# Recurrent mixer with top-2 experts: scores of four heads at once, a transposed input and another order on every engine

## The chip, the cores and the metric

The kernel runs on one core of a Trainium2 chip, as one launch. The metric is the device time of that launch in microseconds; of several runs the median is taken. All data are fp32.

## The reference

The input is 32 sequences of 256 tokens with 128 channels. Each sequence goes through a recurrent mixer, is added to its input and layer-normalised; each token then goes through one shared and 2 of 16 routed experts, and is normalised again. Cut to what matters here:

```python
delta = shifted - h                                  # shifted: the token before
x0 = tanh((h + delta * x_proj_mu) @ xl_w1.T) @ xl_w2.T + xl_b2
x1 = tanh(x0).reshape(B, T, 5, R)
mus = einsum('btnr,hnr->btnh', x1, x_out_w) + x_bias # five mixes: r, w, k, v, g
r = (h + delta * r_mu) @ r_w.T                       # k, v, g alike
w = tanh((h + delta * w_mu) @ w_w1.T) @ w_w2.T + w_b
wd = exp(-exp(w))
def step(S, xs):                                     # per head, 16 x 32 state
    o_t = r_t @ S + sum(r_t * bonus * k_t) * v_t
    S = S * w_t[..., None] + k_t[..., None] * v_t[..., None, :]
o = (groupnorm(o) * gn_weight + gn_bias) * silu(g) @ o_w.T
x = layernorm(x + o)                                 # then router, top 2, experts
logits = x_flat @ router_w + expert_bias
```

## The kernel before

The work goes in 16 units of two sequences (512 tokens). Every engine has a list of its own, `body`, written out by hand; `pipeline` runs it for one iteration after the other, and `at(d, op)` calls `op` for unit i+d. So several units are under way at once, each engine takes its list strictly in order, and the engines meet only at semaphores: `done(eng, name, u)` waits until `name` of unit u is finished, `before(eng, name, u)` until that of an earlier unit is, so that a buffer may be overwritten.

A unit has three parts.

**Part a** makes r, k, v, the decay and the gate. SyncE loads 512 tokens, token by token (`load_h`, L232). TensorE transposes them (`a_turn`, L319), ScalarE copies the result to `hT` (`a_hT`, L610), VectorE makes `delta` (L977) and the lerp (`a_lerp`, L981). `a_adapt0` and `a_adapt1` (L326, L331) make the five mixes' inputs, `a_mix_w_r`, `a_mix_k_v` and `a_mix_g` the mixes, in two banks of PSUM, `P0` and `P1`. VectorE multiplies each by `delta` (`a_mul`, L987) and adds `hT`: for w, r and k itself (`a_add`, L999), for v and g that is done on GpSimd (`a_add`, L865). The projections follow (`a_r`, `a_w`, `a_k`, `a_v`, `a_g`).

**Part b** does the recurrence in chunks of 32 tokens. Scores within a chunk are put together in five levels (`b_level`, L390): level 0 gives pairs of neighbours, level j the scores between the left and the right half of blocks of 2^(j+1) tokens. Between levels GpSimd multiplies decays into K and R (`b_step`, L869: one product for the totals, one for the left halves of K, L882, one for the right halves of R, L884), and VectorE copies what is valid of each level from PSUM into `pair` under a mask (`b_pair`, L1007). The heads are kept apart by masking R: two copies of it, for even and odd heads, so that a group of 32 partitions holds two heads:

```python
for g in range(GROUPS):                       # 4 groups of 32 partitions
    p = slice(32 * g, 32 * g + 32)
    last = mm(psL[32 * c4:32 * c4 + 32, g, c2 * 2 * L:(c2 + 1) * 2 * L].rearrange("p (a t) -> p a t", t=L),
              Ks[p, t], Rs[p, :, t], start=True, stop=True, tile_position=(32 * g, 32 * c4))
```

With 8 chunks that is 32 products per level. Then K is transposed (`b_k_tok`), each chunk's state made (`b_kv`, copied from PSUM by ScalarE, L708), the states chained by a scan over 512 elements (`b_state`, L1024), and the output summed (`b_o`, L430: 16 products for the scores within chunks, L437, and 56 for the states, L445).

**Part c** normalises (GpSimd takes the power -1/2 of 16 variances in `c_o_rstd`, L895), gates, multiplies by `o_w` (`c_attn`), adds the input and normalises, makes the logits (`c_logits`, L467), picks two experts (`c_top`, L1105, with `top_gap` at L1116), finds each token's place (`c_place`, L473 and L1131; `c_slots`, L1166) and scatters the rows to memory, eight indirect DMAs from GpSimd's queue (`c_scatter`, L909). The shared expert runs alongside (`f_up`, L490, four times, and `f_down`, L501).

After the 16 units the routed experts run over tiles of 256 rows, then both results of a token are added and normalised (`e_` and `f_` functions). The lists of TensorE, ScalarE, GpSimd and VectorE stand at L509, L767, L923 and L1197; SyncE's order (`load_h`, a weight load, `load_res`, `write_pad`) at L250.

Of the kernel before, what the change touches and what calls it, by code (L numbers as in the profile page):

```python
# [6 lines left out]
SEQS, T, C = 32, 256, 128  # L7
NH, DK, DV = 4, 16, 32
# [32 lines left out]
COLS = (["x_mu", "xl_b2a", "xl_b2b"] + [f"x_bias{n}" for n in range(NMIX)] + ["w_b", "bonus", "gn_w", "gn_b", "tile_no", "tile_row", "par0", "par1"]  # L41
# [4 lines left out]
MATS = {"xl_w1": (C, 2 * RANK), "xl_w2": (2 * RANK, RANK * NMIX), "x_out_a": (128, C), "x_out_b": (RANK, C),  # L46
        "r_w": (C, HK), "k_w": (C, HK), "w_w1": (C, GATE), "w_w2": (UB * GATE, HK), "v_w": (C, HV), "g_w": (C, HV),
        "ident": (128, 128), "near": (128, L), "token_no": (128, TILES * TOPK),
        "o_w": (HV, C), "before": (128, 128), "ones": (128, 128), "router_w": (C, EXPERTS), "expert_bias": (128, EXPERTS),
# [9 lines left out]
def build(nc, hidden, mats_dram, cols_dram, masks_dram, w1_dram, w2_dram, b2_dram, out):  # L59
# [8 lines left out]
    with ctx:  # L68
# [15 lines left out]
        masks = sb("masks", [128, len(HALVES), L], u32)  # L84
# [14 lines left out]
        h_tok = sb("h_tok", [128, TILES, C])  # L99
        hT = sb("hT", [128, UB, T + 1])  # L100
        delta = sb("delta", [128, UB, T])
        x_lerp = sb("x_lerp", [128, UB, T])
        adapt0 = sb("adapt0", [2 * RANK, UT])
# [9 lines left out]
        R = [ring_flat[:, i * 2 * T:(i + 1) * 2 * T].rearrange("p (a t) -> p a t", t=T) for i in range(2)]  # L113
        K, tot1 = ([ring_flat[:, (n + i) * T:(n + i + 1) * T] for i in range(2)] for n in (4, 6))
        R_near, K_near = sb("R_near", [128, 2, T]), sb("K_near", [128, T])
# [9 lines left out]
        pair = sb("pair", [128, GROUPS, 2, 2, L])  # L125
        k_tok = sb("k_tok", [128, 2, 128])
        kv_sb = sb("kv_sb", [128, 2 * DV, NC])
        chunk_decay = sb("chunk_decay", [128, 2 * DV, NC])
        state = sb("state", [128, 2 * DV, NC])
# [15 lines left out]
        logits = sb("logits", [128, TILES, EXPERTS])  # L145
# [37 lines left out]
        ye = [kv_sb[:, :, :].rearrange("p v c -> p (v c)")[:, i * SUB * C:(i + 1) * SUB * C].rearrange("p (s c) -> p s c", c=C) for i in range(2)]  # L183
# [13 lines left out]
        psP = [pb(f"psP{i}", [128, 512]) for i in range(2)]  # L197
        psB = pb("psB", [128, 4, 512])
        psL = psB[:, :, 0:2 * 2 * L]
        psO = pb("psO", [128, UB, 512])  # L200
        O0, O1 = psO[:, 0, :], psO[:, 1, :]
        P0, P1 = psP[0][:, :], psP[1][:, :]
# [25 lines left out]
        def _(sp):  # L228
# [1146 lines left out]
```

## Time and profile before

| | us |
|---|---|
| median of 3 runs | 1005.73 (1005.6 to 1008.67) |
| the profiled execution, its own time | 1002.0 |
| its span, first to last instruction | 1000.0 |
| TensorE busy in the span | 870.2 (87%) |
| GpSimd, VectorE, ScalarE busy | 558.0, 508.9, 488.3 |
| the state scan of unit 0, of unit 15 | 73.1, 580.4 |

The units take the first 627 us or so, the experts most of the rest. The span is read by stages: in the middle of the units each iteration looks like the one before, so that one iteration, about 34 us long, can be read instruction by instruction. A matmul in fp32 shows as two records, so 16 products stand as x32. PEclk is the granted clock as a share of the full one.

### The profile page before, as it was taken

The numbers are of one execution on the slowest core, as the hardware profiler recorded it, in microseconds if no ns is written. First come the engines' busy times: TensorE is split into PE (matmuls) and PEld (weight loads), VectorE is DVE, ScalarE is ACT, GpSimd is POOL, SyncE is SP. The second block draws the span as 40 slices with busy tenths as digits, with TensorE's granted clock in tenths as the row PEclk, the third lists the DMA queues.
The fourth block names the chain that finished last, engine by engine and source line by source line (L and its number), as shares of the span: only waits on it lengthen the run. The fifth ranks groups of instructions, "written<-read, shape, count | busy, mean of one in ns | idle before, by whom it ended". The sixth has DMA issues, their size and how long they took to land.

```text
span 1000.0 us, 31175 instructions
## 1 busy us (share of the span) xinstructions
PE 870.2 (87%) x11620; PEld 604.4 (60%) x11621; DVE 508.9 (51%) x1478; ACT 488.3 (49%) x1121; POOL 558.0 (56%) x675
## 2 busy tenths in 40 slices
PE   4688899899989998998899877599999999999591
PEld 1233465455445554654465554499999999999440
DVE  2234576767677667766676543233333333333165
ACT  1223554554455545544554332266566666555336
POOL 2233566776676667667766756255555555455444
PEclk9856999999999999999999876799999999999896
DMA  4000111011101120111110151322222222222194
GB/s 138 22 2 3 39 51 50 25 55 53 53 25 50 55 56 22 53 50 41 39 57 29 38 149 60 102 68 65 75 67 64 74 63 60 61 65 62 52 338 117
DMA packets 74366, 63.68 MB, mean 64 GB/s; under 512 B 8050, under 2 KB 65784, under 8 KB 74128
## 3 DMA queue, kind: packets, MB, share of 16 engines
q1 hardware_dynamic: 56592, 40.86, 14.6%
q0 software_dynamic: 9216, 17.07, 5.2%
q10 hardware_dynamic: 8448, 4.20, 1.4%
q8 instruction: 80, 1.31, 0.6%
q14 instruction: 30, 0.25, 0.1%
HBM read 38.55 MB, written 25.63 MB: 64 GB/s over the span
## 4 chain that ended last, share of the span: by engine, by line
PE 70%; DVE 11%; issue 7%; ACT 6%; DMA 3%; POOL 1%; another core or an unknown queue 1%; ACTq 0%; SPq 0%; DVEq 0%; POOLq 0%
PE psB L560 14%; PE psO L571 14%; PE psB L406 7%; PE psP L316 6%; PE psO L505 5%; PE psO L499 4%; PE psP L307 3%; PE psP L335 2%; PE psB L425 2%; PE psO L458 2%; PE psP L329 2%; DVE top_gap L1116 2%; PE psP L551 2%; PE psP L336 2%; ACT w_sb L831 2%
## 5 line engine op out<-in xcount | busy, mean ns | idle before, releaser
L948 POOL DMA_INDIRECT expert_results<-yw_all,rows x160 | 157.5, 984 | 156.6 <-ACT yw_all L810 124.1
L914 POOL DMA_INDIRECT dispatched_rows<-rows,slot x128 | 138.1, 1079 | 58.1 <-DVE dest L1186 27.5
L571 PEld LDWEIGHTS psO<-w_sb,hide 128*128 128x128 f32 x1280 | 155.0, 192 | 6.2 <-issue 2.4
L571 PE MATMUL psO<-w_sb,hide 128*128 x1280 | 156.4, 275 | 0.6 <-ACT hide L802 0.6
L802 ACT ACTIVATE hide<-psB,w_ring 128x256 f32<-128x256 f32 x320 | 125.4, 474 | 61.1 <-PE psB L560 59.9
L560 PE MATMUL psB<-x1T,w_ring 128*128 128x256 f32 x640 | 153.0, 382 | 0.2 <-DVE x1T L1237 0.2
L560 PEld LDWEIGHTS psB<-x1T,w_ring 128*128 128x128 f32 x640 | 116.3, 192 | 13.7 <-issue 0.8
L1250 DVE TENSOR_TENSOR kv_sb<-psO,b_sb 128x256 f32<-128x256 f32 x80 | 34.0, 425 | 174.6 <-PE psO L571 140.6
L810 ACT ACTIVATE yw_all<-kv_sb,rows 128x128 f32<-128x128 f32 x160 | 55.5, 395 | 81.1 <-issue 49.4
L406 PEld LDWEIGHTS psB<-w_ring 32*32 32x32 f32 x4096 | 49.0, 107 | 68.1 <-issue 65.3
L996 DVE SCALAR_TENSOR_TENSOR mixed<-psP,cols,delta 128x512 f32<-128x512 f32 x80 | 58.1, 743 | 59.8 <-PE psP L307 30.8
L499 PE MATMUL psO<-x1T,mats 128*128 128x512 f32 x128 | 77.4, 689 | 6.4 <-ACT w_sb L765 4.4
L406 PE MATMUL psB<-w_ring 32*32 32x64 f32 x4096 | 69.6, 236 | 11.0 <-issue 8.1
L1022 DVE COPY_PREDICATED pair<-masks,psB 128x512 f32<-128x512 uint32 x64 | 46.5, 727 | 61.5 <-PE psB L406 61.0
L765 ACT ACTIVATE w_sb<-psO,cols 128x512 f32<-128x512 f32 x64 | 43.3, 677 | 54.7 <-PE psO L499 48.1
L505 PE MATMUL psO<-mats,w_sb 128*128 128x128 f32 x512 | 64.0, 285 | 0.9 <-ACT w_sb L765 0.9
L505 PEld LDWEIGHTS psO<-mats,w_sb 128*128 128x128 f32 x512 | 61.2, 199 | 3.7 <-ACT w_sb L765 2.4
L899 POOL TENSOR_TENSOR o_rstd<-o_var,minus_half 128x16 f32<-128x16 f32 x16 | 50.9, 3184 | 16.3 <-DVE o_var L1040 13.2
L880 POOL TENSOR_TENSOR tot<-tot 128x64 f32<-128x64 f32 (+1 forms) x64 | 17.1, 267 | 72.2 <-PE psB L406 39.0
L867 POOL TENSOR_TENSOR mixed<-mixed,hT 128x512 f32<-128x512 f32 x32 | 34.7, 1087 | 39.8 <-DVE mixed L996 39.8
L744 ACT ACTIVATE rows<-z,z_shift,z_rstd 128x128 f32<-128x128 f32 x64 | 26.4, 483 | 56.9 <-DVE z_shift L1081 56.9
L1244 DVE COPY w_ring<-w_sb 128x516 f32 x80 | 34.4, 430 | 36.4 <-issue 36.4
(176 smaller groups left out, 1466.8 us busy)
## 6 DMA issues: line engine op xcount, KB each, us to landing
rows<-dispatched_rows SPq DMA_DIRECT2D x80, 132.0 KB
w_sb<-expert_results SPq DMA_DIRECT2D x8, 1024.0 KB, 12.4
h_tok<-in_hidden SPq DMA_DIRECT2D x16, 256.0 KB, 4.6
h_res<-in_hidden SPq DMA_DIRECT2D x16, 256.0 KB, 3.3
out<-w_sb ACTq DMA_DIRECT2D x16, 256.0 KB, 2.3
w_sb<-in_w SPq DMA_DIRECT2D x14, 256.0 KB
expert_results<-yw_all,rows POOLq DMA_INDIRECT x160
dispatched_rows<-pad_rows SPq DMA_DIRECT2D x17, 132.0 KB, 4.1
```

Source lines behind the costliest of these rows:

```text
L316: mm(ps, w, a, start=True, stop=True, **kw).then_inc(sem(f"mix_ps{n}"))
L406: last = mm(psL[32 * c4:32 * c4 + 32, g, c2 * 2 * L:(c2 + 1) * 2 * L].rearrange("p (a t) -> p a t", t=L), Ks[p, t], Rs[p, :, t], start=Tru ...
L499: mm(O1, mat("shared_w1")[:, c * 128:(c + 1) * 128], x1T[u % 2][:, :], start=True, stop=True).then_inc(sem(f"hid_ps{c}"))
L505: last = mm(O1[:, j * 128:(j + 1) * 128], hid[:, c, j * 128:(j + 1) * 128], mat("shared_w2")[:, c * 128:(c + 1) * 128], start=(c == 0), st ...
L560: last = mm(up_ps(p)[:, c // 2, (c % 2) * ST:(c % 2 + 1) * ST], w1b[i % W_RING][:, c * 128:(c + 1) * 128], xTe[p], start=True, stop=True)
L571: last = mm(psO[:, p, s * 128:(s + 1) * 128], hide[p][:, c, s * 128:(s + 1) * 128], w2_sb[:, bass.ds(e, 1), c, :].rearrange("p e c -> p (e ...
L802: last = A(hide[p][:, c, :], psB[:, 2 * p + c // 2, (c % 2) * ST:(c % 2 + 1) * ST], ACT.Relu, bias=w1b[i % W_RING][:, HIDDEN + c:HIDDEN + ...
L810: last = A(yw[i][:, s, :], ye[p][:, s, :], ACT.Copy, scale=row_in[i][:, s, AT_W:AT_W + 1])
L899: G.tensor_tensor(o_rstd[:, :], o_var[:, :], minus_half[:, :], ALU.pow).then_inc(sem("o_rstd"))
L914: G.indirect_dma_start(rows_dram[:, :], bass.IndirectOffsetOnAxis(slot[u % 2][:, j, k:k + 1], 0), rows[k][u % 2][:, j, :], None).then_inc( ...
L948: G.indirect_dma_start(back_dram[:, :], bass.IndirectOffsetOnAxis(row_in[i][:, s, AT_DEST:AT_DEST + 1].bitcast(u32), 0), yw[i][:, s, :], N ...
L996: V.scalar_tensor_tensor(mixed[MIX_BUF[n]][:, :, :], unflat((P0, P1)[MIX_BANK[n]]), col(f"x_bias{n}"), delta[:, :, :], ALU.add, ALU.mult). ...
```

## The change

What it does, part by part:
- R is masked for each of the four heads (four copies instead of two), laid out by chunk and head. A product of a level then covers 64 partitions, all four heads of one sequence, so a level has 16 products instead of 32; levels 1 to 4 compute the right halves only, and their masked copies take half the elements. Levels go alternately to two pairs of banks, and TensorE issues level 1 ahead of level 0.
- The states of even and odd heads are merged: k is copied from PSUM into a zeroed tile in two parts, a scan of 256 elements reads PSUM directly, and 14 products (64 rows, 128 columns, 32 streamed) replace the 56.
- The input comes from a second, transposed array, straight into one of two `hT` buffers; `a_turn`, `a_hT` and `a_lerp` go. The lerp's mix is folded into two weights, made once, so `a_adapt0` has two accumulated products per sequence; `a_adapt1` is split by sequence over `P0` and `P1`.
- The logits are made transposed, with the bias added on ScalarE, and turned by VectorE.
- The additions for v and g move from GpSimd to VectorE, `chunk_decay` from GpSimd to ScalarE.
- All four lists are in a new order.

```diff
             def load_h(u):
-                before(sp, "h_turned", u)
-                sp.dma_start(h_tok[:, :, :], hid_v[:, u * TILES:(u + 1) * TILES, :]).then_inc(sem("h_in"), 16)
+                for n in range(NMIX):
+                    before(sp, f"mixed{n}", u, 2)
+                sp.dma_start(hT[u % 2][:, :, 1:T + 1], hidden_t[:, u * UB:(u + 1) * UB, :]).then_inc(sem(f"h_in{u % 2}"), 16)
...
             def a_adapt0(u):
...
-                done(pe, "x_lerp", u)
-                mm(P1[0:2 * RANK, :], mat("xl_w1"), flat(x_lerp), start=True, stop=True).then_inc(sem("adapt0_ps"))
+                for w, t in ((xl_cur, 1), (xl_prev, 0)):
+                    for b in range(UB):
+                        last = mm(P1[64 * b:64 * b + 64, 0:T], w[:, :], hT[u % 2][:, b, t:t + T], start=(t == 1), stop=(t == 0))
...
             def a_adapt1(u):
+                before(pe, "v_diag", u)
...
-                mm(P0, mat("xl_w2")[0:RANK, 0:128], adapt0[0:RANK, :], start=True, stop=True)
-                mm(P1[0:RANK, :], mat("xl_w2")[RANK:2 * RANK, 128:160], adapt0[RANK:2 * RANK, :], start=True, stop=True).then_inc(sem("adapt1_ps"))
+                for b in range(UB):
+                    p = slice(64 * b, 64 * b + RANK)
+                    mm(psP[b][:, 0:T], mat("xl_w2")[p, 0:128], adapt0[p, :], start=True, stop=True)
+                for b in range(UB):
+                    p = slice(64 * b, 64 * b + RANK)
+                    last = mm(psP[b][0:RANK, T:2 * T], mat("xl_w2")[p, 128:160], adapt0[p, :], start=True, stop=True)
...
             def b_level(u, j):
...
-                        for g in range(GROUPS):
-                            p = slice(32 * g, 32 * g + 32)
+                        for b in range(UB):
+                            p = slice(64 * b, 64 * b + 64)
+                            if j == 0:
+                                k, r, n = K_near[p, c * L:(c + 1) * L], R_near[p, c, :, :].rearrange("p h t -> p (h t)"), NH * L
+                            else:
...
+                            last = mm(to, k, r, start=True, stop=True, tile_position=(64 * b, 32 * c4))
...
+            def b_o_far(u):
+                done(pe, "state", u)
                 for c in range(1, NC):
                     for b in range(UB):
-                        for h in range(NH):
...
+                        last = mm(psB[:, 2 + b, c * DV:(c + 1) * DV], R[u % 2][p, c, :, :].rearrange("p h t -> p (h t)"),
+                                  state[p, :, c - 1], start=False, stop=(c == NC - 1))
...
             def c_logits(u):
...
+                for q in range(4):
+                    last = mm(O0[32 * q:32 * q + 32, 0:TILES * L].rearrange("p (n t) -> p n t", t=L), mat("router_w"), x[:, q, :, :],
+                              start=True, stop=True, tile_position=(0, 32 * q))
...
             def b_step(u, i):
+                if i == 4:
+                    before(pool, "chunk_decay", u)
...
+                if w < 4:
+                    parts = [(r_right[:, :, :, :, k], left.unsqueeze(2).broadcast_to([128, NC, NH, n])) for k in range(w)]
+                elif w > 4:
+                    parts = [(r_right[:, :, :, k, :], left[:, :, k].unsqueeze(2).unsqueeze(3).broadcast_to([128, NC, NH, w])) for k in range(n)]
+                else:
+                    parts = [(r_right[:, :, h, :, :], left.unsqueeze(3).broadcast_to([128, NC, n, w])) for h in range(NH)]
+                for r, l in parts:
+                    last = G.tensor_tensor(r, r, l, ALU.mult)
```

The new lists of TensorE, GpSimd and VectorE, each call as (shift of the unit, function, argument):

```text
TensorE
  (1, a_mix_w_r); (-1, c_attn); (-2, f_up, 3); (1, a_decay_hid); (0, b_level, 3)
  (1, a_w); (1, a_r); (-2, f_down, 0); (0, b_level, 4); (1, a_mix_k_v); (-2, f_down, 1)
  (1, a_mix_g); (0, b_k_tok); (-1, c_turn); (1, a_k); (0, b_kv); (-1, c_logits)
  (0, b_o_near); (1, a_g); (0, b_o_far); (1, a_v); (-1, f_up, 0); (2, a_adapt0)
  (1, b_level, 1); (1, b_level, 0); (-1, f_up, 1); (2, a_adapt1); (-1, c_place)
  (-1, f_up, 2); (1, b_level, 2)
GpSimd
  (0, c_rstd); (1, b_step, 4); (-1, c_scatter, 0); (-1, c_scatter, 1); (-1, c_scatter, 2)
  (2, b_step, 0); (1, c_o_rstd); (2, b_step, 1); (-1, c_scatter, 3); (2, b_step, 2); (2, b_step, 3)
VectorE
  (-2, f_base); (1, a_add, MIX_V); (1, a_gate); (-1, c_logits); (2, a_delta); (0, c_var)
  (-1, c_top); (0, c_norm); (0, c_turned); (1, b_pair, 0); (-1, c_place); (1, b_pair, 1)
  (0, c_gated); (1, b_pair, 2); (2, a_mul, MIX_W); (2, a_add, MIX_W); (2, a_mul, MIX_R)
  (2, a_add, MIX_R); (0, c_z); (1, b_pair, 3); (0, c_bn); (-1, c_slots); (0, c_shift)
  (2, a_mul, MIX_V); (1, b_pair, 4); (2, a_mul, MIX_K); (2, a_add, MIX_K); (2, a_mul, MIX_G)
  (2, a_add, MIX_G); (1, b_state)
```

## Rows read from the trace of the kernel before

**Rows 1.** Busy time by stretch: start:end, length, engines' busy us (x records), PEclk, DMA
```profile
60.00:100.00 40.00, 33.54 (x610) 15.11 (x608) 16.75 (x28) 14.51 (x31) 13.66 (x20) 0.62 0.01 3
...
580.00:620.00 40.00, 28.39 (x227) 17.10 (x227) 19.15 (x102) 11.27 (x21) 23.29 (x23) 0.69 0.31 104
```

**Rows 2.** One iteration by the same view; engines PE, PEld, DVE, ACT, POOL
```profile
341.75:375.80 34.05, 31.23 (x595) 18.40 (x593) 23.70 (x66) 17.54 (x36) 23.57 (x30) 1.00 0.16 46
```

**Rows 3.** The tile state: VectorE's scan, one per unit
```profile
L1029 DVE TENSOR_TENSOR_SCAN state<-chunk_decay,kv_sb x16: 1224/1224/1266, 73.1 to 580.4; 128x512 f32<-128x512 f32 x16
```

**Rows 4.** Timeline of TensorE in one iteration: start, length in us, line, operation
```profile
343.84 1.06 PE L470 MATMUL psO<-mats,x1T 128*128 128x16 f32 x8
344.75 1.10 PE L387 MATMUL psP<-mixed,mats 128*128 128x512 f32 x2
...
346.68 1.08 PE L437 MATMUL psB<-w_sb,pair 128*32 128x128 f32 x32
347.69 0.83 PE L445 MATMUL psB<-state,w_ring 32*32 32x32 f32 x34
...
349.89 1.13 PE L499 MATMUL psO<-x1T,mats 128*128 128x512 f32 x2
350.86 0.60 PE L323 MATMUL psP<-mats,h_tok 128*128 128x128 f32 x4
352.12 0.43 PE L476 MATMUL psO<-either,mats 128*128 128x64 f32 x2 [0.66 <-DVE seen L1127]
...
356.67 1.09 PE L335 MATMUL psP<-adapt,mats 32*128 32x512 f32 x2
357.69 1.04 PE L336 MATMUL psP<-adapt,mats 32*32 32x512 f32 x2
358.66 1.12 PE L499 MATMUL psO<-x1T,mats 128*128 128x512 f32 x2
...
361.56 1.13 PE L316 MATMUL psP<-adapt1a,mats 32*128 32x512 f32 x4
362.61 1.13 PE L499 MATMUL psO<-x1T,mats 128*128 128x512 f32 x2
```

**Rows 5.** One iteration, the instructions of L406 (the levels) alone
```profile
341.75:375.80 34.05, 5.33 (x320) 3.75 (x320) 1.00 0.16 46
```

**Rows 6.** Groups by line and shape, 260 to 500 us: busy, mean ns, idle before
```profile
L914 POOL DMA_INDIRECT dispatched_rows<-rows,slot x56 | 61.2, 1093 | 24.3 <-DVE dest L1186 12.3 <-issue 9.7 <-POOL w_ring L884 2.3
...
L1022 DVE COPY_PREDICATED pair<-masks,psB 128x512 f32<-128x512 uint32 x29 | 21.1, 727 | 27.4 <-PE psB L406 27.4
...
L884 POOL TENSOR_TENSOR w_ring<-w_ring,tot 128x256 f32<-128x256 f32 x29 | 19.3, 667 | 0.0
...
L867 POOL TENSOR_TENSOR mixed<-mixed,hT 128x512 f32<-128x512 f32 x14 | 15.2, 1086 | 6.9 <-DVE mixed L996 6.9
...
L892 POOL COPY chunk_decay<-tot 128x448 f32<-128x448 f32 x7 | 3.9, 555 | 1.1 <-POOL w_ring L884 1.1
```

**Rows 7.** Timeline of GpSimd in the same iteration
```profile
349.54 0.84 POOL L884 TENSOR_TENSOR w_ring<-w_ring 128x256 f32<-128x256 f32 x1
...
353.05 3.22 POOL L899 TENSOR_TENSOR o_rstd<-o_var,minus_half 128x16 f32<-128x16 f32 x1 [0.23 <-issue]
```

**Rows 8.** Timeline of VectorE: top_gap in that iteration, and at the end
```profile
348.68 1.73 DVE L1116 TENSOR_TENSOR top_gap<-top_val 128x4 f32<-128x4 f32 x1
...
583.25 0.15 DVE L1116 TENSOR_TENSOR top_gap<-top_val 128x4 f32<-128x4 f32 x1
```

**Rows 9.** Timeline of TensorE at the start: mixes of units 0 and 1, gate
```profile
18.68 2.08 PE L316 MATMUL psP<-adapt1a,mats 32*128 32x512 f32 x4 [1.44 <-ACT adapt1b L633]
...
35.63 2.07 PE L387 MATMUL psP<-mixed,mats 128*128 128x512 f32 x2 [2.08 <-POOL mixed L867]
...
53.33 2.08 PE L316 MATMUL psP<-adapt1a,mats 32*128 32x512 f32 x4 [0.59 <-ACT adapt1b L633]
```

**Rows 10.** DMA issues: size and median us from issue to landing
```profile
h_tok<-in_hidden SPq DMA_DIRECT2D x16, 256.0 KB, 4.6
```

More of the change, by code:

```diff
@@ L124, in build @@
         tot = {m: sb("tot" + m, [128, T // int(m)]) for m in lv[1:]}
[L125 to L129, printed above, removed]
+        pair = sb("pair", [128, UB, 2, NH, L])
+        k_tok = sb("k_tok", [128, 2, 2, 128])
+        chunk_decay = sb("chunk_decay", [128, DV, NC])
+        state = sb("state", [128, DV, NC])
         o_sb = two("o_sb", [128, UT])
@@ L499, in f_up, with f_down @@
                 mm(O1, mat("shared_w1")[:, c * 128:(c + 1) * 128], x1T[u % 2][:, :], start=True, stop=True).then_inc(sem(f"hid_ps{c}"))
-            def f_down(u):
-                done(pe, "hid3", u)
-                for j in range(TILES):
+            def f_down(u, half):
+                if half == 0:
+                    done(pe, "hid3", u)
+                for j in range(2 * half, 2 * half + 2):
                     for c in range(HC):
@@ L646, in a_r @@
                 act.nop(nofuse=True)
-                for par in range(2):
-                    last = A(R[u % 2][:, par, :], P1[:, 0:T], ACT.Copy, scale=col(f"par{par}"))
+                for h in range(NH):
+                    last = A(R[u % 2][:, :, h, :], P1[:, 0:T].rearrange("p (c t) -> p c t", t=L), ACT.Copy, scale=col(f"head{h}"))
                 last.then_inc(sem("r_done"))
@@ L755, in c_x1T, with c_logits @@
                 A(x1T[u % 2][:, :], O0, ACT.Copy).then_inc(sem("x1T"))
+            def c_logits(u):
+                done(act, "logits_ps", u)
+                before(act, "logits", u)
+                act.nop(nofuse=True)
+                A(logits_T[:, :], O0[:, 0:TILES * L], ACT.Identity, bias=col("router_b")).then_inc(sem("logits_T"))
             def c_top_exp(u):
@@ L850, in _ @@
             G.memset(minus_half[:, :], -0.5)
-            G.memset(hT[:, :, 0:1], 0.0)
+            for p in range(2):
+                last = G.memset(hT[p][:, :, 0:1], 0.0)
+            last.then_inc(sem("hT_edge"))
             G.memset(seen[:, 0, :], 0.0)
+            G.memset(k_tok[:, :, :, :], 0.0)
             G.memset(ones_row[:, :], 1.0)
@@ L989, in a_mul @@
                 if n == MIX_W:
+                    done(dve, "delta", u)
                     before(dve, "g_ps", u)
@@ L1109, in c_top @@
                 for j in range(TILES):
-                    last = V.max(top_val[:, j, :], logits[:, j, :])
+                    last = V.max(top_val[:, j, :], logits[:, j, 0:EXPERTS])
                 last.then_inc(sem("top_steps"))
@@ L1352, in pack @@
     putc("tile_row", p.astype(np.float32) * ST)
-    for par in range(2):
-        putc(f"par{par}", ((p // DK) % 2 == par).astype(np.float32))
+    for n in range(NH):
+        putc(f"head{n}", ((p // DK) % NH == n).astype(np.float32))
     for h in range(HC):
         putc(f"shared_b1_{h}", f("shared_b1")[0][h * 128:(h + 1) * 128])
-    masks = np.stack([((s // w) % 2 == 0) & (t // w == s // w + 1) for w in HALVES], 1).astype(np.uint32)
+    right = np.arange(L // 2)[None, :]
+    masks = np.stack([((s // w) % 2 == 0) & (s // (2 * w) == right // w) for w in HALVES], 1)
+    masks = np.tile(masks, (1, 1, 2 * NH)).astype(np.uint32)
     b1 = f("routed_b1").reshape(EXPERTS, HC, 128).transpose(0, 2, 1)
```

333 lines of the change are left out of this document (164 added, 169 removed).

## The prediction

> **What bounds the kernel now.** I read the busy time by stretch first. While the units run, one iteration takes 34.05 us and TensorE is busy for 31.23 of them, at full granted clock; VectorE has 23.70, GpSimd 23.57, ScalarE 17.54 [rows 2]. The reader is to see that only TensorE has hardly any time left. The state scan then gives the rhythm: 16 scans from 73.1 to 580.4 us, so 507.3 / 15 = 33.82 us per unit [rows 3]. Last comes TensorE's timeline of one iteration [rows 4]: its operations start one behind the other, and its waits are small, such as 0.66 us ahead of the places. So each microsecond of TensorE that goes is worth about one per unit, 15 times, until another engine or a chain of waits takes over. At both ends it is different: at the start the granted clock is 0.62, and TensorE waits for results between its steps [rows 1, 9]; after the last scan a chain of small steps decides. The experts' stage keeps its code but for the tile that a result lies in, and I count it as unchanged.
>
> **The change, part by part, per unit.**
> - Levels. They take 5.33 us for 320 records, 16.7 ns each [rows 5]. Half the records at this price are 2.66 us; level 0 streams 128 columns instead of 64, for which I add 0.25. That is 2.9, a gain of 2.4. Bounds: all of 2.67 if only records count. If only groups of rows ran side by side, 6,144 columns in two groups would stand against 10,240 in four, 1.2 times the time, a loss of 1.1. Against that bound: 16 near products of 128 columns, which share their rows and differ in the columns of the array, take 1.01 us from start to start (346.68 to 347.69), about what one product of 512 columns over the whole array takes (1.10) [rows 4]. Column groups do run side by side, so I stay near the record price.
> - Far products. Now 349.89 - 347.69 = 2.20 us [rows 4]. The 14 new ones load 128 columns of weights each and stream 32. The nearest row is the logits, 8 records with weights of 128 columns and 16 streamed: 344.75 - 343.84 = 0.91, or 0.114 each [rows 4]. 28 of these are 3.2 in a row; as the two sequences lie on different halves of the rows, pairs can run together, as the two mixes do, which need 1.05 for 512 columns each (361.56 to 362.61) [rows 4]. I take 1.8, a gain of 0.4; bounds 1.6 and 3.2, a loss of 1.0. The Trainium skill (TensorE: Matmul & The Clock Gate, section LDWEIGHTS (loading the stationary operand)) says that the time of a load goes with its columns, whatever the rows; an estimate from its figure, 28 loads of 128 columns in a row, is 3.0 us, which would make this a loss of 0.8.
> - Logits: 0.91 becomes four products of 128 columns in four column groups, a quarter of the near products' 1.01, so 0.25: a gain of 0.65.
> - Transposes: 0.60 goes [rows 4]. With them go ScalarE's copy and VectorE's lerp.
> - adapt1: 358.66 - 356.67 = 1.99 for two products, one behind the other [rows 4]. The new ones come in pairs of the same shape on different rows, like the mixes: 1.05, a gain of 0.95; nothing if they don't overlap.
> - State products and adapt0 stream as many columns as before: 0.
>
> The sum is 2.4 + 0.4 + 0.65 + 0.6 + 0.95 = 5.0, which brings 33.82 to 28.8 us of TensorE. All good bounds together give 28.3, all bad ones 34.7.
>
> **The other engines.** GpSimd multiplies all four copies of R, 512 elements per level instead of 256. 256 cost 0.667 on average, 0.84 for the strided first one, and 512 in an addition 1.086 [rows 6, 7]. The code issues 1, 2, 4, 2, 1 pieces: I take 1.3 + 1.33 + 2.0 + 1.33 + 1.3 = 7.3 against 3.5, so 3.8 more (bounds 2.0 with 1.09 per level, 6.2 if all pieces of 256 cost 0.84). Two additions (2.17) and the chunk decays (0.56) go [rows 6]. That is 24.6, and with 0.17 us of issue at each of 8 scatters (9.7 / 56) 26.0 of 28.8. VectorE: four masked copies halve (727 ns now [rows 6], so about 1.4 less), the scan halves (1.22 [rows 3], so 0.6 less), the lerp goes and two additions of as many elements come: 22 to 23 instead of 23.70. ScalarE loses the copies of the input and the states and gets two more of R, the decays and the logits: about 18. None of these sums passes TensorE's.
>
> **What is late next.** The longest chain that the new lists close is this: far products, ScalarE's copy and square, variance, power, GpSimd's step 1, level 2. From the end of the far products to the power it took 353.05 - 349.89 = 3.16, and the power 3.22 [rows 4, 7]; step 1 is then about 2.2: 8.6 us. TensorE has v, three shared-expert products, adapt0, adapt1, two levels and the places in between, some 7.9. It waits 0.7 there. So I take 28.8 + 0.7 = 29.5 us per unit. Behind level 2 stand the mixes of the next unit; behind a late power stand step 1, the last two scatters and steps 2 and 3. The four copies of R on ScalarE are covered by half of f_down and level 4; if TensorE came to the mixes of k and v sooner, they would cost up to 1 us.
>
> **Queues.** The input load waits for all five mixes two units back, and behind it in SyncE's queue stand a weight load, the residual's load and the padding rows. The load lands in 4.6 us [rows 10]; pieces per channel are 2 KB and no smaller than before, and two buffers give it most of an iteration. I cost it at nothing; without that cover it would be those 4.6 us.
>
> **Both ends.** At the start, mixes of unit 0 begin at 18.68 and those of unit 1 at 53.33, of which 17.7 us lie behind the gate's product at 35.63 [rows 9]: values, transposes, copy, delta, lerp, adapt0 and adapt1 follow each other there, at half the clock. Without three of these and with a shorter adapt1, I take 3 us off unit 0 and 8 off unit 1 (bounds 6 and 15 together). After the last scan, near products (1.01 us) no longer stand behind it: 1.
>
> **Sum.** 15 x (33.82 - 29.5) = 64.8, and 11, and 1: 76.8 us. Against the profiled execution's 1002.0 that is 925.2. The median of the runs is 3.7 us above it, so I forecast **929 us**. With periods of 28.5 to 30.5 it is 914 to 944.
>
> **Rivals.**
> - *VectorE is locked out by GpSimd.* top_gap, on 4 elements a partition, takes 1.73 us beside GpSimd's step 0, which ends at 350.38, and 0.15 in a quiet stretch [rows 7, 8]. In the new lists the selection of experts falls beside the power and step 1, which is longer than step 0 was; places and pair 0, for which level 2 waits, stand behind it. If it is held to the end of step 1, level 2 comes 2 to 3 us later: 31.5 to 32.5 per unit, 951 to 974 us. For: the 0.66 us ahead of the places are this stall already. Against: no row shows VectorE held up beside the power itself, only beside step 0. By the Trainium skill (SBUF — State Buffer, section SBUF: two separate sides) VectorE with two SBUF inputs and GpSimd take turns on a port pair, one locked out for a whole instruction of the other; the row agrees that it is locked out, and shows it for three instructions. Chance 0.20.
> - *TensorE gains less.* Far loads in a row (+1.4), adapt1 unpaired (+0.95) or dearer levels: 32 to 33.5 per unit, 965 to 995 us. Chance 0.12.
> - *No waits at all*, and a shorter start: 28.3 or less, 895 to 912. Chance 0.08.
> - *The order doesn't close.* The lists are cut at another place, and if a loop over several engines is longer than the one found above, the period stays near 34 and only the ends gain: 988 to 1005. Chance 0.04.
> - *Slower: the clock falls.* With TensorE at 28.39 busy of 40 us the granted clock was 0.69 at the end of the units, where matmuls run at 1.2 instead of 2.4 GHz part of the time [rows 1]. If each iteration has a hole long enough, part of its 28.8 us doubles. It decides from 77 / 28.8, nearly 3 periods' worth at the lower level; with 5, 1005 + 2.3 x 28.8, some 1070 us. Against: 8.6 us of chain lie beside 7.9 of work. Chance 0.06.
>
> **Numbers.** The forecast has 0.50. A measurement of this kernel can tell about 0.3% from no change. Faster takes the forecast, the first three rivals and half of the fourth: 0.92; within 0.3% 0.02; slower 0.06. The range, 897 to 976, leaves out some 0.05 below and 0.15 above.
>
> **What would show it.** Right: scans some 29.5 us apart; L406's successor near 2.9 us per unit, the far products near 1.8, adapt1 near 1.05; TensorE still busy for over 90% of an iteration; GpSimd near 25. Lock-out: top_gap or its neighbours at 2 us and more, TensorE waiting for seen or pair. Wrong: a granted clock under 1 in mid-course, or waits of over 2 us per iteration on TensorE.

## The result, and the profile after

The changed kernel takes 991.08 us (median of 10 runs, 982.61 to 996.66), the kernel before 1006.67 in the same session (10 runs): 0.9837 of the time, with an interval of 0.9796 to 0.9878. It is faster, clear of the noise though not surely by 2%, but by 15.6 us where 76.8 were forecast, and the time lies 15 us above the forecast range. Here and below, ratios and their intervals compare fast runs alone, so that they can differ a little from the quotient of two medians, and the median of experiment 8 holds one slow run (961.34). The profiled execution took 988.42 us, with a span of 986.4.

The tile state first: its scan, with nanoseconds (least, median, most) and the first and last start.

```profile
L1059 DVE TENSOR_TENSOR_SCAN state<-chunk_decay,psB x16: 679/687/689, 60.5 to 570.5; 128x256 f32<-128x256 f32 x16
```

The start came 12.6 us forward (73.1 in [rows 3]), what follows the last scan is 3.7 us shorter (986.4 - 570.5 against 1000.0 - 580.4), but (570.5 - 60.5) / 15 = 34.0 us per unit is no better than the 33.82 of before [rows 3]. All of the gain is in the ends; the middle, where 4.3 us per unit were expected, gained nothing.

One iteration by busy time (columns as in [rows 1, 2]), and an early one:

```profile
190.93:224.48 33.55, 28.60 (x373) 16.72 (x371) 22.25 (x70) 17.54 (x38) 24.14 (x32) 0.97 0.16 46
89.41:120.85 31.44, 28.13 (x414) 17.14 (x403) 21.72 (x68) 19.57 (x44) 22.18 (x31) 1.00 0.15 42
```

TensorE's busy time fell from 31.23 [rows 2] to 28.60, yet the iteration is nearly as long as before: TensorE now idles for 5 us of it. The waits on TensorE (total, times, longest) say where:

```profile
PE psB L458 <- issue: 33.0, 70, 1.0
PE psP L309 <- DVE mixed L1027: 18.8, 14, 1.9
...
PE psB L426 <- POOL w_ring L921: 10.9, 13, 3.2
```

The last two are waits for other engines, 1.3 and 0.7 us per unit. The first is a wait for nothing that the profile shows, in the near products (L458). TensorE's timeline of that iteration, with a stretch of unit 1 ahead of it:

```profile
89.81 0.39 PE L494 MATMUL psO<-x1T,mats 128*32 128x128 f32 x8
90.03 1.05 PE L458 MATMUL psB<-w_sb,pair 128*32 128x128 f32 x32
91.00 1.13 PE L396 MATMUL psP<-mixed,mats 128*128 128x512 f32 x2
...
199.38 0.70 PE L341 MATMUL psP<-adapt,mats 32*128 32x256 f32 x4
200.01 0.62 PE L344 MATMUL psP<-adapt,mats 32*32 32x256 f32 x4
200.56 0.43 PE L501 MATMUL psO<-either,mats 128*128 128x64 f32 x2
...
217.83 1.08 PE L446 MATMUL psB<-w_sb,k_tok 128*32 128x128 f32 x32
218.73 0.40 PE L494 MATMUL psO<-x1T,mats 128*32 128x128 f32 x8
219.43 0.27 PE L458 MATMUL psB<-w_sb,pair 128*32 128x128 f32 x1 [0.31 <-issue]
220.16 0.42 PE L458 MATMUL psB<-w_sb,pair 128*32 128x128 f32 x3 [0.46 <-issue]
220.89 0.27 PE L458 MATMUL psB<-w_sb,pair 128*32 128x128 f32 x1 [0.30 <-issue]
221.60 0.41 PE L458 MATMUL psB<-w_sb,pair 128*32 128x128 f32 x3 [0.44 <-issue]
222.30 0.34 PE L458 MATMUL psB<-w_sb,pair 128*32 128x128 f32 x1 [0.29 <-issue]
223.02 1.53 PE L458 MATMUL psB<-w_sb,pair 128*32 128x128 f32 x23 [0.38 <-issue]
224.48 1.76 PE L396 MATMUL psP<-mixed,mats 128*128 128x512 f32 x2
```

In unit 1 the 32 records run in one piece, 0.97 us from start to start. In this one they come one to three at a time, one helping every 0.7 us, until the last 23 run through: 224.48 - 219.43 = 5.05 us. From the start of L458 to the start of the next operation it is 1.87 us in unit 0, at half the clock, 0.97 in unit 1, and 4.27 to 5.05 in all of units 2 to 14, 62.5 us for the thirteen. At unit 1's price they would take 12.7, so 49.8 us are lost there, and this iteration would be 33.55 - 4.06 = 29.5 us long. The iterations in mid-course go up to 36.2 us, and over the 15 periods (510.0 - 49.8) / 15 = 30.7 us are left per unit. What ran beside it is in GpSimd's timeline:

```profile
214.54 1.08 POOL L943 DMA_INDIRECT dispatched_rows<-rows,slot  x1 [0.18 <-issue]
215.92 1.05 POOL L943 DMA_INDIRECT dispatched_rows<-rows,slot  x1 [0.30 <-issue]
...
221.07 0.96 POOL L943 DMA_INDIRECT dispatched_rows<-rows,slot  x1 [0.30 <-issue]
```

Scatters 0 to 2, six indirect DMAs, are issued in one burst from 214.54 to 222.03. The pauses begin inside it, and the last ends 1 us behind it (223.02). When units 0 and 1 have their near products, GpSimd has issued no scatter yet. The kernel before has its scatters one at a time, two indirect DMAs each, with steps between. The iteration of [rows 4] has a small pause of the same kind in it, which begins inside the second DMA of such a pair (the part of L445 ahead of the pause stands in [rows 4]). First TensorE, then GpSimd:

```profile
348.97 0.99 PE L445 MATMUL psB<-state,w_ring 32*32 32x32 f32 x78 [0.45 <-issue]
```

```profile
347.70 0.98 POOL L914 DMA_INDIRECT dispatched_rows<-rows,slot  x1 [0.30 <-issue]
```

So the sign of it was in the trace of before, 0.45 us long.

### The profile page after: what moved, and what is told of

Same layout as the page of the kernel before. It is cut to its first block, busy times and chain, and to the rows that moved or that the text cites. A ratio compares the mean times of both kernels' runs of the same rounds, so it can differ in the third digit from the quotient of the medians.

```text
span 986.4 us, 24200 instructions
## 1 busy us (share of the span) xinstructions
PE 843.1 (85%) x8068; PEld 593.6 (60%) x8069; DVE 476.8 (48%) x1496; ACT 489.0 (50%) x1153; POOL 563.8 (57%) x709
## 4 chain that ended last, share of the span: by engine, by line
PE 71%; issue 8%; DVE 7%; ACT 5%; POOL 5%; another core or an unknown queue 2%; DMA 2%; ACTq 1%; DVEq 0%; SPq 0%; POOLq 0%
PE psB L588 14%; PE psO L599 14%; PE psO L531 7%; PE psP L318 5%; PE psB L458 4%; PE psB L468 4%; PE psP L309 3%; PE psO L524 3%; ACT w_sb L858 3%; POOL o_rstd L928 3%; PE psP L396 3%; PE psB L426 2%; PE psP L390 2%; PE psP L332 2%
## 5 line engine op out<-in xcount | busy, mean ns | idle before, releaser
L943 POOL DMA_INDIRECT dispatched_rows<-rows,slot x128 | 129.7, 1013 | 38.7 <-issue 35.7
L921 POOL TENSOR_TENSOR w_ring<-w_ring,tot 128x128 f32<-128x128 f32 (+2 forms) x160 | 123.0, 790 | 0.0
L1277 DVE TENSOR_TENSOR K<-psO,b_sb 128x256 f32<-128x256 f32 x80 | 34.0, 425 | 173.7 <-PE psO L599 134.7
L837 ACT ACTIVATE yw_all<-K,rows 128x128 f32<-128x128 f32 x160 | 55.5, 394 | 82.5 <-issue 49.5
L792 ACT ACTIVATE w_sb<-psO,cols 128x512 f32<-128x512 f32 x64 | 43.7, 682 | 71.4 <-PE psO L524 67.5
L531 PEld LDWEIGHTS psO<-mats,w_sb 128*128 128x128 f32 x512 | 65.8, 209 | 21.4 <-issue 18.8
L531 PE MATMUL psO<-mats,w_sb 128*128 128x128 f32 x512 | 71.5, 298 | 1.7 <-issue 0.9
L458 PE MATMUL psB<-w_sb,pair 128*32 128x128 f32 x512 | 42.3, 324 | 33.2 <-issue 33.0
L908 POOL TENSOR_TENSOR tot<-tot 128x128 f32<-128x128 f32 (+4 forms) x80 | 22.3, 279 | 84.1 <-ACT R_near L679 42.2
L1027 DVE TENSOR_TENSOR mixed<-mixed,hT 128x512 f32<-128x512 f32 x80 | 56.8, 711 | 2.2
L309 PE MATMUL psP<-mixed,mats 128*64 128x256 f32 x192 | 36.9, 466 | 18.8 <-DVE mixed L1027 18.8
L458 PEld LDWEIGHTS psB<-w_sb,pair 128*32 128x32 f32 x512 | 22.3, 126 | 50.7 <-issue 50.5
```

Source lines behind the costliest of these rows:

```text
L309: i = mm(ps[64 * b:64 * b + 64, 0:T], w, x[:, b, :], start=True, stop=True)
L458: mm(psB[32 * h:32 * h + 32, 2 + b, c2 * 128:(c2 + 1) * 128], pair[:, b, c2, h, :], v_diag[u % 2][:, b, c2, h, :, :].rearrange("p c v -> p ...
L531: last = mm(O1[:, j * 128:(j + 1) * 128], hid[:, c, j * 128:(j + 1) * 128], mat("shared_w2")[:, c * 128:(c + 1) * 128], start=(c == 0), st ...
L921: last = G.tensor_tensor(r, r, l, ALU.mult)
L943: G.indirect_dma_start(rows_dram[:, :], bass.IndirectOffsetOnAxis(slot[u % 2][:, j, k:k + 1], 0), rows[k][u % 2][:, j, :], None).then_inc( ...
```

## The experiments

My first theory was another one: that the new state products, which write PSUM in steps of 8 elements, slow what stands behind them. Experiments 1 to 3 were made for it and killed it. The second theory, that GpSimd's burst of indirect DMAs holds up TensorE's instructions, is the subject of 4 to 12. The table at the end puts all of them side by side.

**1. State products dense, copied for the scan.** (kv_packed)

```diff
-                to = psB[:, 1, 0:DV * NC].rearrange("p (v c) -> p c v", c=NC)
+                to = psB[:, 1, 0:DV * NC].rearrange("p (c v) -> p c v", c=NC)
...
+                A(kv_sb[:, :, :], psB[:, 1, 0:DV * NC].rearrange("p (c v) -> p v c", c=NC), ACT.Copy).then_inc(sem("kv_sb"))
```

> The changed kernel, but the state products write PSUM densely (chunk, then value), and ScalarE copies the 256 values to SBUF in the order of the scan, which reads them there. Theory (the products' writes in steps of 8 elements are slow and hold TensorE up, and the stall shows in the near products behind them): near products back to about 1.0 us with no pauses inside, the scan starts some 1 us after the state products, 3 to 4 us less per unit, total 925 to 950 us, granted clock near 1 in mid-course. Rival A (the near products themselves stall, on instructions or on their weights): pauses of 3 to 4 us inside them stay, total 985 to 1000. Rival B (accumulating in PSUM is what is slow): stays too, since the products still accumulate.

983.63 us, 0.9793 of before (0.9739 to 0.9846), an interval that overlaps that of the changed kernel. The pauses in the near products are still there, 30.0 us. The theory falls for this place.

**2. Near products behind the gate's product.** TensorE's list only:

```diff
-                at(0, b_o_near)
                 at(1, a_g)
+                at(0, b_o_near)
```

> The changed kernel with one edit in TensorE's list: the gate's product stands between the logits and the near products. Theory (slow writes of the state products): the pauses stand behind the logits still, now in the gate's product or ahead of it, and the near products run in about 1.0 us; total within 1% of the changed kernel. Rival A (the near products stall by themselves): gate 1.0 us, pauses of 3 to 4 us still inside the near products.

958.62 us (one run). The gate's long product (two records of 512 columns) now takes part of the burst and loses only 5.3 us to pauses, the near products 20.5 instead of 33.0. So the pauses belong to a stretch of time, and not to what the products read or write; long products hide most of them, as far as this one run shows.

**3. The kernel before with PSUM written in steps of 16.**

```diff
-                        last = mm(psB[32 * g:32 * g + 32, 1, c2 * 256:(c2 + 1) * 256], k_tok[:, c2, 32 * g:32 * g + 32],
+                        last = mm(psB[:, 1, :].rearrange("p (v x) -> p x v", x=16)[32 * g:32 * g + 32, c2 * 8:(c2 + 1) * 8, :], k_tok[:, c2, 32 * g:32 * g + 32],
```

> The kernel before, with one thing added: the state products write PSUM in steps of 16 elements instead of densely, and ScalarE reads them back accordingly. Theory: the same stall of 3 to 6 us per unit appears behind the state products, total 1050 to 1100 us. Rival A or B: no new pause, total within 1% of the kernel before (0.99 to 1.01).

1008.03 us, 1.0017 of before (0.9987 to 1.0047): the strided writes cost nothing that can be measured.

**4. One scatter ahead of step 0, two behind it.** GpSimd's list only:

```diff
                 at(-1, c_scatter, 0)
+                at(2, b_step, 0)
                 at(-1, c_scatter, 1)
                 at(-1, c_scatter, 2)
-                at(2, b_step, 0)
```

> The changed kernel with one edit in GpSimd's list: step 0 stands behind the first scatter instead of behind the third, so two indirect DMAs run, then step 0, then four. New theory (while GpSimd issues indirect DMAs one behind the other, TensorE gets no new instructions; after some 3 us it runs dry and pauses until the burst is over): the pauses inside the near products, 2 to 4 us per unit, shrink to under 1.5 us, because the burst of six is cut and its rest falls behind them; total 945 to 970 us. Rival (the near products stall for a reason of their own, where they stand): pauses as before, total 980 to 997.

980.28 us, 0.972 (0.9665 to 0.9776). The pauses move with the scatters. The near products lose 3.6 us instead of 33.0, and level 0, which now runs beside a burst of four (from 189.59 to 194.66), loses 22.1:

```profile
191.94 0.82 PE L426 MATMUL psB<-R_near,K_near 64*32 64x128 f32 x9
193.21 0.41 PE L426 MATMUL psB<-R_near,K_near 64*32 64x128 f32 x3 [0.44 <-issue]
193.98 0.28 PE L426 MATMUL psB<-R_near,K_near 64*32 64x128 f32 x1 [0.37 <-issue]
194.70 0.27 PE L426 MATMUL psB<-R_near,K_near 64*32 64x128 f32 x1 [0.45 <-issue]
195.43 0.59 PE L426 MATMUL psB<-R_near,K_near 64*32 64x128 f32 x18 [0.46 <-issue]
```

Here too the last ends within 1 us of the burst. The power now stands behind the burst, step 1 behind the power, and the next levels wait 30.5 us in all for the pair that VectorE makes late.

**5. The burst put into the kernel before.** GpSimd's list of before, with scatters 0 to 2 in a row ahead of step 0:

```diff
                 at(-1, c_scatter, 0)
-                at(2, b_step, 0)
                 at(-1, c_scatter, 1)
+                at(-1, c_scatter, 2)
+                at(2, b_step, 0)
```

Further down, where scatter 2 stood, scatter 3 now stands, ahead of step 2.

> The kernel before with one edit in GpSimd's list: the first three scatters one behind the other ahead of step 0, the fourth between steps 1 and 2, as in the changed kernel; all else as before. New theory: TensorE now pauses for 1.5 to 3.5 us per unit inside the near or far products, which had 0.45 us; total 1025 to 1050 us. Rival: no new pauses on TensorE, total within 1% of before.

1103.96 us, 1.0929 of before (1.0868 to 1.0991), with nothing of the change but the order of the scatters. The pauses in the far products go from 7.4 us in 16 pieces to

```profile
PE psB L445 <- issue: 60.8, 110, 1.2
```

and the mean granted clock from 100 to 500 us from 1.00 to 0.85. This is more than I expected, and the dearest form of the mechanism: 112 small records stand beside the burst here. The time holds both, the pauses and the lower clock that came with them.

**6. Experiment 4 with six plain DMAs per unit from SyncE's queue**, 128 rows of 528 bytes each, beside the near products:

```diff
+            def mirror(u):
...
+                        sp.dma_start(mirror_dram[(j * TOPK + k) * 128:(j * TOPK + k + 1) * 128, :], rows[k][u % 2][:, j, :]).then_inc(sem(f"mirrored{u % 2}"), 16)
```

> The kernel with the scatters split, and with six plain DMAs from SyncE's queue added per unit where the burst of six had stood: the same 128 rows of 528 bytes each, to a scratch tensor that nothing reads. If it is the traffic of row-sized packets that keeps instructions from TensorE: pauses of 2 us and more per unit are back in the near products, total 15 to 40 us above the split kernel. If it is GpSimd's own issuing of indirect DMAs: no pauses beyond the split kernel's, total within 1% of it.

980.73 us (one run) against 980.28. The transfers ran beside the near products, at 122 GB/s from 212 to 222 us, and these stayed in one piece:

```profile
218.82 1.06 PE L469 MATMUL psB<-w_sb,pair 128*32 128x128 f32 x32
```

So it is not the traffic of such rows. That leaves the indirect DMAs themselves, or their issue by GpSimd, which 10 to 12 take apart.

**7. Experiment 4 with experiment 2's order on TensorE.** (split_near_behind)

> The scatters split, and the near products behind the gate's product in TensorE's list. New theory: the gate's long product gives the instruction queue time to fill as well, so pauses per unit fall under 1 us; total 935 to 960 us. If pauses come at the near products wherever these stand: 955 to 985.

980.05 us, 0.9715 (0.966 to 0.9769), no better than experiment 4: the pauses sit in level 0 (18.4 us), where the order of gate and near products changes nothing, and the wait for the pair stays (27.2).

**8. No two scatters in a row.** GpSimd's list becomes: scatter 0, step 0, scatter 1, power, step 1, scatter 2, step 2, scatter 3, step 3.

> The changed kernel with all four scatters apart, a step between each two, as in the kernel before; nothing else changed. If bursts of indirect DMAs are what starves TensorE: no pause over 0.7 us in near products or levels, under 1 us per unit in all, period 30.5 to 32 us, total 940 to 965 us. If what is left is the chain over power, step 1, VectorE's pair and level 2 (2.5 us in the split kernel): pauses gone but the period still 32 to 33, total 965 to 980 us.

952.13 us, 0.9471 (0.9402 to 0.9541). The pauses are gone: the near products lose 1.6 us in 16 units and take 0.98 or 0.99 us in each of units 1 to 14. The pair of scatter 0 also lies elsewhere: where it ends at 209.99, the near products start at 211.96. What is left is a wait that was new in experiment 4:

```profile
PE psB L426 <- DVE pair L1040: 34.5, 13, 3.0
```

**9. Two, one, one, and the near products behind the gate.** Scatters 0 and 1 ahead of step 0, scatter 2 behind step 1, scatter 3 behind step 2; TensorE as in experiment 2.

> Two scatters, step 0, power, step 1, one scatter, step 2, one scatter, step 3; and the near products behind the gate's product. A burst of four ends about when the near products begin, and nothing stands between step 0 and the power, so neither pauses nor a late power: period 29.5 to 31 us, total 925 to 955 us. If step 3 behind a scatter makes level 4 late, 1 to 2 us of waiting for GpSimd per unit there and 950 to 970 us.

938.15 us, 0.9311 (0.9266 to 0.9356), the fastest kernel here. The groups of scores have no pause at all and the gate's product 1.6 us, though four indirect DMAs stand in a row; the clock is 0.98 from 100 to 500 us, and the scans stand (522.8 - 60.5) / 15 = 30.8 us apart. The largest waits left are:

```profile
PE psP L309 <- DVE mixed L1027: 22.8, 14, 1.9
PE psB L426 <- POOL w_ring L921: 18.2, 22, 3.2
```

**10 and 11. What it is in the issuing: six DMAs more from GpSimd, plain or indirect.** Both have experiment 8's list, with the six put ahead of scatter 0, where the changed kernel has its burst. Same rows, same bytes, a scratch tensor of the same size as target.

```diff
+                        G.dma_start(mirror_dram[n:n + 128, :], rows[k][u % 2][:, j, :]).then_inc(sem(f"scattered{u % 2}"), 16)
```

```diff
+                        G.indirect_dma_start(mirror_dram[:, :], bass.IndirectOffsetOnAxis(mirror_row[:, n:n + 1], 0),
+                                             rows[k][u % 2][:, j, :], None).then_inc(sem(f"scattered{u % 2}"), 16)
```

> The list of e8_scatter_spread (952.1 us; near products paused 1.6 us in all 16 units), with six transfers more in a unit, put directly ahead of scatter 0 and so in the place where the changed kernel has its burst. They are plain DMAs of 128 rows of 528 bytes to a scratch tensor that nothing reads, but issued by GpSimd, not by SyncE as in e6_plain_dma_burst. Theory A: any transfer that GpSimd issues itself, plain or indirect, in a burst keeps instructions from TensorE. Then the near products or level 0 show pauses marked issue again, 3 to 5 us a unit as in the changed kernel (33.0 us in all and more, as eight transfers now stand in a row), and the time is 1000 us or more. Theory B: only transfers whose rows are looked up in an index do so. Then those groups stay below 8 us in all, and the time goes up only by what GpSimd's list gets longer: from about 26 us of a period of 31.2 us by six times 1 to 1.3 us to 32 to 34 us, so 965 to 995 us.

> As e10_plain_burst_gpsimd, but the six added transfers take their rows from an index, as the scatters do; rows, bytes, place and number are the same. Both theories: pauses marked issue return in the near products and in level 0, 3 to 6 us a unit (50 to 90 us in all), and the time is 1000 to 1060 us, GpSimd's list of 34 us and the lower clock included. If they do not return, the pauses of the changed kernel do not come from the burst, and the whole second theory falls.

Plain: 953.29 us, as good as experiment 8's 952.13, less than the 965 to 995 expected. Indirect: 1071.1 us, above the 1000 to 1060 expected (one run each, beside 1014.69 for before). Experiment 10's timelines, of TensorE and of GpSimd:

```profile
210.73 0.39 PE L459 MATMUL psB<-w_sb,pair 128*32 128x128 f32 x4
211.41 0.38 PE L459 MATMUL psB<-w_sb,pair 128*32 128x128 f32 x2 [0.29 <-issue]
212.12 0.44 PE L459 MATMUL psB<-w_sb,pair 128*32 128x128 f32 x6 [0.33 <-issue]
212.86 0.87 PE L459 MATMUL psB<-w_sb,pair 128*32 128x128 f32 x20 [0.30 <-issue]
```

```profile
206.47 3.36 POOL L954 DMA_DIRECT2D mirror_rows<-rows  x6
210.14 1.05 POOL L944 DMA_INDIRECT dispatched_rows<-rows,slot  x1 [0.30 <-issue]
211.50 0.99 POOL L944 DMA_INDIRECT dispatched_rows<-rows,slot  x1 [0.30 <-issue]
```

The six plain DMAs take 3.36 us of GpSimd, 0.57 each. The three pauses begin beside the pair of indirect ones behind them, which the plain ones have pushed beside the near products; but as pauses come with a delay, it could still be the plain ones. They are 11.9 us in all, over the 8 that I had set as the line for theory B, so this run alone does not decide; experiment 12 was made for that. In experiment 11 the burst is eight indirect DMAs long, from 193.32 to 203.94, and the near products last from 197.35 to 203.98:

```profile
197.35 0.40 PE L460 MATMUL psB<-w_sb,pair 128*32 128x128 f32 x2
198.20 0.38 PE L460 MATMUL psB<-w_sb,pair 128*32 128x128 f32 x3 [0.44 <-issue]
...
203.26 0.65 PE L460 MATMUL psB<-w_sb,pair 128*32 128x128 f32 x3 [0.77 <-issue]
203.98 1.95 PE L398 MATMUL psP<-mixed,mats 128*128 128x512 f32 x2
```

In units 2 to 14 they take 6.33 to 9.01 us each.

**12. The six plain DMAs behind scatter 0 instead of ahead of it.**

```diff
-                at(-1, c_mirror)
                 at(-1, c_scatter, 0)
+                at(-1, c_mirror)
```

> As e10_plain_burst_gpsimd, but the six plain DMAs stand behind scatter 0 instead of ahead of it. In e8_scatter_spread scatter 0 ends 2 us ahead of the near products (209.99 against 211.96) and GpSimd then idles for 3.9 us, so the six plain DMAs, 3.4 us long, now fall directly beside the near products, and the pair stands where it stood there. Theory B (only indirect DMAs hold TensorE up; the 11.9 us of pauses in e10_plain_burst_gpsimd came from the pair, which had been pushed beside the near products): the near products are whole again, at most 3 us of pauses in all and 0.97 to 1.1 us each, and the time is 940 to 958 us. Theory A' (plain ones issued by GpSimd do it too, only less): the near products show 8 us of pauses and more, 1.5 to 3 us each.

948.19 us (one run, beside 1012.74 for before). The plain DMAs now lie directly beside the near products, and these are whole:

```profile
211.54 3.27 POOL L954 DMA_DIRECT2D mirror_rows<-rows  x6
```

```profile
213.51 1.06 PE L459 MATMUL psB<-w_sb,pair 128*32 128x128 f32 x32
```

They take 0.98 or 0.99 us in each of units 2 to 14, with 0.4 us of pauses in all. So the pauses of experiment 10 came from the pair, and of the DMAs tried only those whose rows are looked up in an index do it.

All kernels side by side; period is the distance of the first and the last scan by 15, pauses are the waits marked issue of TensorE's score and state groups and of the gate's product, clock the granted one from 100 to 500 us:

| kernel | us | most indirect DMAs in a row | period | pauses | clock |
|---|---|---|---|---|---|
| before | 1006.67 | 2 | 33.8 | 15.9 | 1.00 |
| 3, before, strided | 1008.03 | 2 | 34.3 | 15.1 | 0.97 |
| 5, before, bunched | 1103.96 | 6 | 40.3 | 68.3 | 0.85 |
| changed | 991.08 | 6 | 34.0 | 33.0 | 0.93 |
| 1, state products dense | 983.63 | 6 | 33.4 | 30.0 | 0.96 |
| 2, near behind gate | 958.62 | 6 | 32.1 | 25.8 | 0.94 |
| 4, split | 980.28 | 4 | 33.5 | 26.6 | 0.94 |
| 6, split, plain from SyncE | 980.73 | 4 | 33.5 | 27.3 | 0.94 |
| 7, split, near behind gate | 980.05 | 4 | 33.4 | 21.7 | 0.93 |
| 8, spread | 952.13 | 2 | 31.2 | 2.2 | 0.94 |
| 9, two-one-one | 938.15 | 4 | 30.8 | 1.6 | 0.98 |
| 10, plain burst | 953.29 | 2 | 31.9 | 12.8 | 0.98 |
| 11, indirect burst | 1071.10 | 8 | 38.2 | 50.0 | 0.85 |
| 12, plain behind scatter 0 | 948.19 | 2 | 31.5 | 1.0 | 0.92 |

The pauses count gaps only; the products between them are slow as well, so that a unit loses more than the gaps (49.8 us against 33.0 in the changed kernel).

## Why the prediction was wrong

**The sum for TensorE held where its terms can be read one by one.** Levels: 2.43 us busy in the iteration, 2.9 forecast. Far products: 1.76, 1.8 forecast. The Trainium skill's rule on loads, which the prediction weighed there (TensorE: Matmul & The Clock Gate, section LDWEIGHTS (loading the stationary operand)), came to 3.0 for loads in a row. The trace does not show that sum: the loads lie in pairs on different rows and overlap, 1.76 us with their products. adapt1: 200.56 - 199.38 = 1.18, 1.05 forecast. Logits 0.22 (89.81 to 90.03), 0.25 forecast. Without the pauses this iteration is 29.5 us, the number of the sum, but the mean is 30.7, 1.2 over it. The waits of the levels for GpSimd are 10.9 / 15 = 0.7 us per unit, the forecast size, though 3.2 us of them are one wait at the start; in mid-course it is some 0.45.

**The step that failed** is the one on the other engines: GpSimd's list was costed "with 0.17 us of issue at each of 8 scatters", as time of GpSimd alone, and the sentence "None of these sums passes TensorE's" closed it. The idle time marked issue ahead of the scatters [rows 6] was read as a price that GpSimd pays. The order in which the scatters stand was costed at nothing. The runs show that TensorE pays, and by the burst: 3.8 us per unit for six in a row, 49.8 of the 67.5 us by which 15 periods missed the forecast (510.0 against 442.5). Experiment 5 shows the same term with nothing else of the change.

**What was not foreseen beside it** is that the wait for mixed at L309, VectorE being late ahead of the decay, would grow: it is 18.8 us, where the kernel before has 14.9 for the same wait (at L307). The trace leads it back to indirect DMAs as well, the pair of scatter 3. The four lines are from the timelines of TensorE, GpSimd, VectorE and TensorE:

```profile
202.58 0.46 PE L426 MATMUL psB<-w_ring,K 64*32 64x64 f32 x32 [0.45 <-POOL w_ring L921]
203.94 0.96 POOL L943 DMA_INDIRECT dispatched_rows<-rows,slot  x1 [0.30 <-issue]
205.44 0.43 DVE L1052 COPY_PREDICATED pair<-masks,psB 128x256 f32<-128x256 uint32 x1 [1.82 <-remote]
207.53 0.65 PE L309 MATMUL psP<-mixed,mats 128*64 128x256 f32 x4 [1.48 <-DVE mixed L1027]
```

Level 2 is over on TensorE at 203.04, but VectorE, which sits idle for it, begins its copy only at 205.44, 0.5 us after the pair of indirect DMAs is through; mixed comes behind that copy, and TensorE waits for it. (The view writes remote where it can't name what ended a wait.) Such waits ahead of these copies are 19.3 us in all. In experiments 8 and 12, where level 2 starts behind the scatter between steps 1 and 2, they are gone, and the wait for mixed is 3.5 and 3.4 us, all of it at the start; in experiment 9, where level 2 stands beside that scatter again, they are 28.6, and the wait for mixed is 22.8, with a period 1.3 us over the forecast. No run was made for this alone. Nor is the rest of the 17.7 us divided up: against before, the wait for mixed grew by only 3.9, and the granted clock was lower in the same stretch (0.93 against 1.00).

**The rivals.** VectorE's lock-out did not come where it was looked for: top_gap takes 146 ns on average over its 16 instances, against the 1.73 us of [rows 8]. It now stands beside the power: in the iteration shown, it starts at 197.28 and takes 0.15 us, while the power runs from 196.41 to 199.34. By the Trainium skill (SBUF — State Buffer, section SBUF: two separate sides) a whole instruction of the other engine is waited out; beside this power the trace shows no such wait. "The order doesn't close" named a range that holds the result, 988 to 1005, and a period near 34 with the gain in the ends alone, which is what came. But its reason was a loop over several engines, and the missing time lies in pauses in which TensorE waits for no engine; so it met the number by luck. "The clock falls" was forecast as the consequence of a hole in each iteration, with a time above that of before; the clock did fall (0.93 from 100 to 500 us, against 1.00), beside holes of another origin, and the time stayed below that of before. The two marks that the prediction set for being wrong, a granted clock under 1 in mid-course and over 2 us of waits per iteration, are both in the profile.

**The ends.** 12.6 us at the start and 3.7 at the end, 16.3 together, against 11 and 1.

**What stays open.** By what path an indirect DMA's issue holds up TensorE's instructions. The pauses do not start with the burst but 1 to 5 us into it, and in experiment 9, with four in a row from 205.93 to 210.80, the state products (L446, 208.89 to 209.79) beside the third and fourth are not broken up; the gate's product follows, and the near products start at 211.69, behind the burst. That would fit a stock of instructions which TensorE uses up first, but no run measured a stock. And it is not only new instructions that are late: what TensorE has finished is made known late too. In the changed kernel's iteration above, the scan waits for it:

```profile
223.25 0.69 DVE L1059 TENSOR_TENSOR_SCAN state<-chunk_decay,psB 128x256 f32<-128x256 f32 x1 [3.77 <-remote]
```

The state products are over at 218.91, and VectorE and the decay are ready by 219.48; the scan starts at 223.25, when the last pause is over. In the trace, the semaphore by which the state products report rises 4.1 to 4.2 us after their last record in all of units 2 to 14, and within 0.05 us in units 0 and 1. In experiment 9, too, the scan starts 1.9 us behind state products that were not broken up (211.88 against 209.97). So the hold-up may as well sit where TensorE's work ends as where its instructions come in. The Trainium skill (Runtime: NRT & Kernel Launch, section Instruction fetch mechanics) says that each engine fetches its instructions through a DMA queue of its own, ahead of their use, mostly hidden. The trace has one packet of that kind from 214 to 224 us, so a row of such packets is not what the pauses are; whether that fetch has a part in it, no run here shows.

## What to carry to other kernels

Indirect DMAs issued by GpSimd have a second price, on TensorE: place them two at a time, with GpSimd's arithmetic between them, or, where more stand in a row, beside long products rather than beside rows of small ones, as experiment 9 does. Keep even a pair away from a product for whose result another engine is waiting. When a list is reordered, read what each moved instruction does to the other engines, and look in the trace of before for the small form of it: a pause marked issue that begins in or just behind another engine's instruction each time is hardly a rate of issue. And when a sum of busy time holds but the period does not, compare the same operation in the first units, before the whole pipeline runs, with one in mid-course.

## What the runs showed of the hardware

- Six indirect DMAs in a row on GpSimd (0.96 to 1.08 us each, 1.26 to 1.38 apart in the burst shown) turn 32 small TensorE records of 0.97 us into 4.27 to 5.05 us, eight into 6.33 to 9.01; records then come in helpings of one to six, about every 0.7 us. In the kernel before, the same burst beside 112 records costs 9.3% of the whole time, with the granted clock down to 0.85.
- Beside indirect DMAs, TensorE's finished products reach the engine that waits for them late: the scan starts 4.3 us behind the state products beside six in a row (223.25 against 218.91), and a copy starts 2.4 us behind level 2 beside a pair (205.44 against 203.04).
- A plain DMA issued by GpSimd takes 0.57 us of it against some 1.0 for an indirect one, and six of them in a row left the products beside them at 0.99 us (experiment 12); so did six from SyncE's queue at 122 GB/s.
- TensorE's granted clock sank with the long pauses (0.85 in experiments 5 and 11), but not with the short ones of experiment 10 (0.98). In experiments 8 and 12, almost without pauses but with 34.5 and 35.6 us of waits for pair, it was 0.94 and 0.92.
- Products of 64 rows that run in pairs, and loads of weights with them, overlap: 28 loads of 128 columns with their products, 1.76 us.
